# Cross-attention and mixture of experts on one core: the gathers of the expert stage moved between a pair's two scatters

**Trace summary.** One profiled execution on the slowest core, in us unless ns is written; L12 is line 12 of the kernel. 1 busy time (PEld: TensorE's weight loads), 2 busy tenths in 40 slices (PEclk: granted clock), 3 DMA queues, 4 the chain that ended last, 5 costly groups with the idle time before them and its releaser, 6 DMA issues.

```text
span 1627.7 us, 32816 instructions
## 1 busy us (share of the span) xinstructions
PE 1564.3 (96%) x9689; PEld 1356.6 (83%) x9690; DVE 1158.3 (71%) x2413; ACT 752.9 (46%) x2001; POOL 503.8 (31%) x656
## 2 busy tenths in 40 slices
PE   8999999999999999999999999999987999899994
PEld 5889898898989898898989898898964878788883
DVE  7867777776877777776877777776764856566663
ACT  4645353544535353535535353535443544444442
POOL 2212112121212112121212111221203767676664
PEclk9999999999999999999999999999999999999997
DMA  9011111011111111011111111010306755666665
GB/s 325 34 50 55 39 39 52 32 45 45 33 45 58 39 39 52 32 45 42 36 45 58 38 40 52 32 45 26 103 27 209 167 103 103 103 106 118 105 103 78
DMA packets 71466, 113.73 MB, mean 70 GB/s; under 512 B 8336, under 2 KB 34192, under 8 KB 71440
## 3 DMA queue, kind: packets, MB, share of 16 engines
q0 software_dynamic: 18928, 39.66, 13.8%
q1 hardware_dynamic: 52512, 73.75, 13.4%
HBM read 76.89 MB, written 36.50 MB: 70 GB/s over the span
## 4 chain that ended last, share of the span: by engine, by line
PE 87%; DMA 3%; DVE 3%; issue 3%; ACT 2%; POOL 1%; POOLq 1%; DVEq 0%; SPq 0%; ACTq 0%
PE bank L633 24%; PE bank L634 23%; PE bank L635 23%; PE bank L767 4%; DMA rows_out<-ysb,ids 2%; PE bank L976 2%; PE bank L811 2%; PE bank L698 1%; PE bank L697 1%; PE bank L686 1%; PE bank L677 1%; PE bank L676 1%; PE bank L802 1%; PE bank L1009 1%; DMA xg<-xn_rows,idg 1%
## 5 line engine op out<-in xcount | busy, mean ns | idle before, releaser
L1046 ACT ACTIVATE tT_hi<-bank 128x512 fp32r<-128x512 f32 x256 | 152.6, 596 | 227.9 <-PE bank L767 166.9
L1062 ACT ACTIVATE probs<-probs,negmax 128x128 f32<-128x128 f32 x512 | 199.0, 391 | 96.2 <-DVE negmax L1327 94.7
L1859 POOL TENSOR_TENSOR rotc<-rotc,rots 128x256 f32<-128x256 f32 x64 | 47.2, 737 | 577.7 <-DVE rots L1372 577.7
L1287 DVE TENSOR_TENSOR tT_lo<-bank,tT_hi 128x512 fp32r<-128x512 f32 x256 | 173.8, 686 | 48.9 <-ACT tT_hi L1046 46.6
L633 PE MATMUL bank<-Bo_hi,tT_hi 128*128 128x512 f32 x512 | 204.8, 400 | 0.2 <-DVE tT_lo L1287 0.2
L634 PE MATMUL bank<-Bo_lo,tT_hi 128*128 128x512 f32 x512 | 202.3, 395 | 0.0
L635 PE MATMUL bank<-Bo_hi,tT_lo 128*128 128x512 f32 x512 | 201.9, 394 | 0.0
L1951 POOL DMA_INDIRECT rows_out<-ysb,ids x72 | 126.1, 1751 | 82.2 <-DVE ysb L1787 27.6
L634 PE MATMUL bank<-kvT_lo,q_abs 128*128 128x128 f32 x512 | 141.4, 276 | 0.0
L635 PE MATMUL bank<-kvT_hi,q_abs 128*128 128x128 f32 x512 | 140.6, 275 | 0.0
L1322 DVE SCALAR_TENSOR_TENSOR probs<-bank,rstd,outside 128x512 f32<-128x512 f32 x128 | 95.6, 747 | 50.5 <-PE bank L635 50.5
(11 more groups left out here) (247 smaller groups left out, 4471.6 us busy)
## 6 DMA issues: line engine op xcount, KB each, us to landing
xn<-x_t SPq DMA_DIRECT2D x16, 512.0 KB, 3.5
xin<-x SPq DMA_DIRECT2D x16, 512.0 KB, 4.2
x<-x SPq DMA_DIRECT2D x32, 256.0 KB, 2.7
rows_out<-x SPq DMA_DIRECT2D x32, 256.0 KB, 2.0
xn_rows<-xn SPq DMA_DIRECT2D x32, 256.0 KB, 2.0
wi<-L_ffn_wi SPq DMA_DIRECT2D x16, 512.0 KB, 4.7
xn<-ctx SPq DMA_DIRECT2D x15, 512.0 KB, 3.5
up_r<-W_up SPq DMA_DIRECT2D x4, 1024.0 KB, 13.9
```

Source lines behind the costliest of these rows:

```text
L1046: act.activation(dst, o[:, n0:n1], ACT.Copy).then_inc(hi_done, 1)
L1062: ins = act.activation(probs[:, h, :], probs[:, h, :], ACT.Exp, bias=negmax[:, h:h + 1], accum_out=rowsum[:, h:h + 1])
L1287: ins = dve.tensor_tensor(dst, o[p0:p1, n0:n1], hi_part.bitcast(F32), ALU.subtract)
L1859: pool.tensor_tensor(c_[:, :, 0:h], c_[:, :, 0:h], s_[:, :, h:R], ALU.subtract).then_inc(rot_done, 1)
```

**Old kernel.**

| | before |
|---|---|
| median of three runs | 1631.79 us |
| the profiled execution | 1629.5 us, span 1627.7 us |
| TensorE (PE) busy | 1564.3 us, 96% |
| VectorE (DVE) busy | 1158.3 us, 71% |
| GpSimd (POOL) busy | 503.8 us, 31% |
| scatters `rows_out<-ysb,ids` | x72, 126.1 us of GpSimd, mean 1751 ns |
| mean granted clock of TensorE | 0.989 |

**Task.**

```python
x = x + xattn(layernorm(x), ctx, itok)        # 32 x 128 tokens of 512, 16 heads
# then the expert layer, over all 4096 tokens, on layernorm(x):
logits = xf @ w_gate                           # 8 experts
top_logits, top_idx = top_k(logits, 2)
weights = softmax(top_logits)
sorted_x = xf[token_ids]                       # every token twice, in order of its experts
h0 = ragged_dot(sorted_x, wi_0, group_sizes)   # 512 -> 256
h1 = ragged_dot(sorted_x, wi_1, group_sizes)
out_sorted = ragged_dot(silu(h0) * h1, wo, group_sizes)   # 256 -> 512
x = x + (the two rows of each token, weighted and added)
```

**Patch.** GpSimd's program for a pair has its two scatters apart. The copies and gathers of a later pair, which stood behind both scatters, stand between the first and the second. The copies of the scatter's indices (`rows_of`) stand ahead of the first scatter as before. Each scatter keeps its waits, and the last two pairs, for which there is nothing to gather, have both scatters together.

```diff
-            def add(n, k):
+            def rows_of(n, k):
                 for s in range(2):
                     wait(pool, y_added[s], n * 16 - 16)
                     col = pool.value_load(col_of[0:1, bass.ds(n * 2 + (s - 2), 1)], min_val=0, max_val=PADCOL)
                     pool.tensor_copy(ids[s][k][:, :], listed[:, bass.ds(col, 1), 0]).then_inc(ids_ready[s], 1)
-                for s in range(2):
-                    other = pool.value_load(wait_of[0:1, bass.ds(n * 2 + (s - 2), 1)], min_val=16, max_val=16 * AHEAD)
-                    pool.wait_ge(ids_ready[s], n)
-                    pool.wait_ge(y_done[s], n)
-                    pool.wait_ge(y_added[s], n * 16)
-                    hold(pool, y_added[1 - s], other)
-                    pool.indirect_dma_start(out, ...).then_inc(y_added[s], 16)
+
+            def add(s, n, k):
+                other = pool.value_load(wait_of[0:1, bass.ds(n * 2 + (s - 2), 1)], min_val=16, max_val=16 * AHEAD)
+                pool.wait_ge(ids_ready[s], n)
+                pool.wait_ge(y_done[s], n)
+                pool.wait_ge(y_added[s], n * 16)
+                hold(pool, y_added[1 - s], other)
+                pool.indirect_dma_start(out, ...).then_inc(y_added[s], 16)
+
+            def add_around(n, k):
+                rows_of(n, 1 - k)
+                add(0, n, 1 - k)
+                gather_next(n + 1, 1 - k)
+                add(1, n, 1 - k)

             gather_next(0, 0)
             gather_next(1, 1)
-            add(1, 0)
-            with pool.Fori(1, PAIRS // 2) as m:
+            add_around(1, 1)
+            with pool.Fori(1, PAIRS // 2 - 1) as m:
                 for k in range(2):
-                    gather_next(m * 2 + k, k)
-                    add(m * 2 + k, 1 - k)
-            add(PAIRS, 1)
+                    add_around(m * 2 + k, k)
+            add_around(PAIRS - 2, 0)
+            for n, k in ((PAIRS - 1, 0), (PAIRS, 1)):
+                rows_of(n, k)
+                for s in range(2):
+                    add(s, n, k)
```

More of the change, by code:

```diff
@@ L1942, in add @@
                     pool.tensor_copy(ids[s][k][:, :], listed[:, bass.ds(col, 1), 0]).then_inc(ids_ready[s], 1)
-                for s in range(2):
-                    other = pool.value_load(wait_of[0:1, bass.ds(n * 2 + (s - 2), 1)], min_val=16, max_val=16 * AHEAD)
-                    pool.wait_ge(ids_ready[s], n)
-                    pool.wait_ge(y_done[s], n)
-                    pool.wait_ge(y_added[s], n * 16)
-                    hold(pool, y_added[1 - s], other)
-                    pool.indirect_dma_start(out, bass.IndirectOffsetOnAxis(ap=ids[s][k][:, 0:1], axis=0),
-                                            ysb[s][k][:, :], None, compute_op=ALU.add).then_inc(y_added[s], 16)
+            def add(s, n, k):
[4 more added lines that the diff above has]
+                hold(pool, y_added[1 - s], other)
+                pool.indirect_dma_start(out, bass.IndirectOffsetOnAxis(ap=ids[s][k][:, 0:1], axis=0),
+                                        ysb[s][k][:, :], None, compute_op=ALU.add).then_inc(y_added[s], 16)
+            def add_around(n, k):
[3 more added lines that the diff above has]
+                add(1, n, 1 - k)
             gather_next(0, 0)
             gather_next(1, 1)
-            add(1, 0)
-            with pool.Fori(1, PAIRS // 2) as m:
+            add_around(1, 1)
+            with pool.Fori(1, PAIRS // 2 - 1) as m:
                 for k in range(2):
-                    gather_next(m * 2 + k, k)
-                    add(m * 2 + k, 1 - k)
-            add(PAIRS, 1)
+                    add_around(m * 2 + k, k)
[4 more added lines that the diff above has]
+                    add(s, n, k)
             for s in range(2):
```

**After the run.** Faster: a run takes 0.55% less time than it did.

| | before | after |
|---|---|---|
| median | 1631.97 us (six runs, 1630.93 to 1634.18) | 1624.38 us (six runs, 1619.61 to 1625.64) |
| ratio to before, 95% interval | | 0.9945 (0.9932 to 0.9958) |
| the profiled execution | 1629.5 us, span 1627.7 us | 1624.7 us, span 1623.0 us |
| GpSimd (POOL) busy | 503.8 us | 514.7 us |
| mean granted clock of TensorE | 0.989 | 0.987 |

The change takes 7.6 us off the median. The ratio, which goes by all six runs of each, stands for 9.0 us with an interval of 6.9 to 11.1 us.

What follows compares the result with a forecast made beforehand. TensorE was taken to bound the expert stage at 9.57 us a pair; -12.5 us of its losses and +3.4 us at the end gave -9.1 us, so 1622.7 us, 8 times in 10 between 1618.5 and 1628.5.

Steps and rivals of the forecast that it cites:

- Both losses of TensorE are removed, -12.5 us: Expert stage, 1287.79 to 1405.61 us: waits for late gathers and slower matmuls behind them, 6.5 + 6.0 us, both removed.
- The moved gathers wait for nothing new: Gathers placed between a pair's scatters: the tokens they overwrite were turned before the first scatter can start, so no added wait.
- The last four scatters are a chain of empty tiles, and it starts later against its product, +3.4 us: Kernel's end: second scatter 7.2 us behind the first, chain 5.8 us behind that, at 1592.9 instead of 1602.0; costs 3.4 us.
- The sum, -9.1 us: Whole kernel: -12.5 us on TensorE and +3.4 us at the end, together -9.1 us.
- The way to slower: Expert stage: copies and gathers collide with VectorE's subtractions; half a microsecond in each of 34 pairs, about 1640 us; slower 0.05.

**Why the prediction was right, and what it had too large.**

**The main cause.** Where an expert begins at the second tile of a pair, that tile's scatter must wait until the first one has landed. In the old order the gathers of later tokens stood behind that wait. At two places TensorE came to the end of its work before the tokens were there, and lost 12.5 us. With the gathers between the scatters the wait is filled by them, and TensorE keeps its 9.57 us a pair from the second pair's turn (its transposing of that pair's tokens) to the last. The stretch from that turn to the product of the last pair but one shrank from 341.4 to 328.9 us. With the old order kept and only the waits between the two kinds of scatters gone (the odd tiles added into a tensor of their own), that stretch took 328.8 us, and 328.8 us with the new order too. So this wait ahead of the gathers is the cause, and shown.

Not every such wait cost TensorE time, which the forecast doesn't explain. The kernel before had five, of 3.9 to 4.3 us (up to the scatters at 1302.37, 1343.26, 1384.94, 1426.03 and 1560.05 us), and only the first and the third made gaps. Behind the second, GpSimd's timeline of the kernel before has

```profile
1343.26 1.57 POOL L1951 DMA_INDIRECT rows_out<-ysb,ids  x1 [4.13 <-PE bank L976]
...
1347.33 0.99 POOL L1922 DMA_INDIRECT xg<-xn_rows,idg  x1 [0.31 <-issue]
1348.33 2.23 POOL L1942 COPY ids<-listed 128x1 int32 x2
...
1357.79 2.40 POOL L1942 COPY ids<-listed 128x1 int32 x2
```

The last gather, at 3.7 us from issue to landing (median before), was there at 1351.0 us for the turn at 1351.68 us: nearly all of GpSimd's lead was gone. Its next three rounds took 9.5 to 9.6 us, with the slow index copies shown here, so it regained next to nothing, and the third wait came on top. That a gap needs a wait and a lead already used up is how these rows read; no run took the slow copies away.

**Both losses of TensorE are removed, -12.5 us.** Right: 341.4 - 328.9 = 12.5 us. The forecast took the lost time from the spacing of the turns, which holds the slower matmuls behind a gap as well as the gap itself; the waits alone would have given 7.7 us, as the view of waits of the kernel before has them for TensorE from 1290 to 1602 us (us in total, times, longest us):

```profile
PE bank L976 <- DMA xg<-xn_rows,idg: 7.7, 4, 3.3
```

The slower matmuls are seen behind the first gap. TensorE had waited 3.2 us for its tokens, and then the granted clock was 0.50, the lower level of 1.2 GHz: 6 matmuls in 2 us, against 13 from 1317 to 1319 us at a clock of 1.00 (window; length, then PE, PEld, DVE, ACT and POOL busy; granted clock, DMA share, GB/s):

```profile
1313.00:1315.00 2.00, 2.00 (x6) 1.59 (x5) 0.69 (x1) 0.34 (x1) 1.15 (x4) 0.50 1.06 124
```

**The moved gathers wait for nothing new.** Right: in nearly every round the first gather started with 0.8 us idle behind its index copies and the second with 0.3 us behind its neighbour, as before.

**The last four scatters are a chain of empty tiles, and it starts later against its product, +3.4 us.** Right in kind, too large: 2.4 us. The step that was mis-sized is the distance between the first and the second scatter of a pair. It was taken as 7.2 us, from a round of the kernel before in which the index copies ran slowly; in the last round that gathers it was 5.95 us (1585.41 to 1591.36 us), with copies of 1.31 us instead of 2.88. With both scatters kept together in that last round the chain again began 1.7 us behind its product, and from the second turn to the end the kernel took 355.7 us instead of 358.7; 2.3 us of this came from the chain's start, 1.1 us from faster landings.

**The sum, -9.1 us.** From the second turn to the end the profile shows -9.9 us (368.6 to 358.7), and the medians -7.6 us; the ratio of all runs stands for -9.0 us with an interval of 6.9 to 11.1, and the forecast lies within it. That it comes so near is in part luck: the rows of the one execution that it was worked out from hold a loss of 12.5 us, while the time of a kernel moves by several us from run to run ahead of this stretch. The spans of the two profiled executions differ by 4.7 us only, since the unchanged stretch ahead was 5.3 us longer in the one after. In six profiled executions the second turn came between 1259.07 and 1265.03 us, with no order of its own: 1265.03 with the old order and separate tensors, 1260.29 with the new.

**The way to slower: copies colliding with VectorE, and GpSimd's round above 9.57 us.** The collision is real, the outcome isn't. From 1300 to 1590 us the groups of GpSimd's copies (busy us, mean ns), after:

```profile
L1916 POOL COPY idg<-listed 128x1 int32 x62 | 51.1, 1110 | 0.0
L1942 POOL COPY ids<-listed 128x1 int32 x62 | 35.5, 899 | 0.0
```

and before, from 1300 to 1600 us:

```profile
L1916 POOL COPY idg<-listed 128x1 int32 x62 | 31.1, 719 | 0.0
L1942 POOL COPY ids<-listed 128x1 int32 x60 | 22.2, 420 | 0.1
```

A copy of one number per partition takes 1110 instead of 719 ns. How it comes is seen in one round, in VectorE's timeline and GpSimd's of the kernel after:

```profile
1404.84 2.36 DVE L1775 TENSOR_TENSOR wo_lo<-wos,wo_hi 128x1024 fp32r<-128x1024 f32 x2 [1.04 <-ACT wo_hi L1254]
```

```profile
1404.31 2.92 POOL L1916 COPY idg<-listed 128x1 int32 x2
```

The copies end at 1407.23 us, VectorE's two subtractions at 1407.20 us. The Trainium skill, "SBUF — State Buffer", section "Who interferes with whom", says that a VectorE instruction with two inputs in SBUF contends with a GpSimd instruction that reads SBUF; the trace agrees, with 2.92 us for two copies that take 0.9 us elsewhere. Most of these 33 us more of copies went into time in which GpSimd would have idled: its idle time ahead of the scatters fell from 63.2 to 38.1 us in these windows, and no turn of TensorE was late.

**What to carry to other kernels.**

When an engine issues both the loads that a later stage needs and stores that must wait for each other, put the loads between the stores: the landing time of the one (5 us here) pays for the other. Then look at the end of the stage, where the order has nothing left to hide behind, and put the old order back in the last round (2.3 us at the start of the last chain here, by the rows of one profile each; the run times don't resolve it). Price a gap of TensorE by the spacing of a row that comes once a round, not by the wait alone: here 12.5 us against 7.7 us of waits.

**What the runs showed of the hardware.**

An engine that falls behind need not catch up although its round has slack on paper. With the gathers ahead of both scatters GpSimd had rounds of 9.4 to 9.6 us near the end, each with 2.2 to 2.3 us for the two copies of the gathers' indices, and stayed a whole pair behind; the same work took it 8.7 us a round on average in the kernel before (first scatters at 1575.94 and 1593.37 us, two rounds apart), where these copies took 0.9 us. That the collisions hold it in step with VectorE is how I read these rows; no run took them away.

The stretch ahead of the experts' second pair varied by 6 us between executions with the same instructions. From 1250 to 1260 us the granted clock was 1.00 in the two profiles with the earliest turns (1259.07 and 1260.29 us) and 0.72 to 0.83 in the other four. That is more than half of what this change is worth, and more than the 2.4 us at the end, which only the rows could resolve. Why it varies was not tried.
